# Cross-attention and routed FFN block: layer norm shifts moved to GpSimd, routing intermediates moved to PSUM, attention loop written out

**Profiler page.** How to read it: one execution, slowest core, us unless ns; L and a number is a source line. 1 busy time by engine, 2 the same in 40 slices (tenths; PEclk the granted TensorE clock), 3 DMA queues, 4 the chain that set the end, 5 groups by cost and what they waited for, 6 DMA issues and landing times.

```text
span 295.4 us, 5940 instructions
## 1 busy us (share of the span) xinstructions
PE 246.9 (84%) x1587; PEld 220.5 (75%) x1588; DVE 208.5 (71%) x468; ACT 113.7 (38%) x281; POOL 164.8 (56%) x138
## 2 busy tenths in 40 slices
PE   7995988884998779899087999899999999999900
PEld 7884767662876668777065899899999999999800
DVE  3879899959999869894999477745555555555416
ACT  2421142324225354231225594445555555555200
POOL 7745569897356798669840477763323323323310
PEclk9988799998579996999655699999999999999965
DMA  5979980000000001000011213232111111000049
GB/s 151 280 207 407 265 330 2 3 1 0 0 3 0 18 9 36 9 0 18 18 36 37 61 51 103 82 109 76 43 48 41 45 50 53 27 18 24 9 149 278
DMA packets 22506, 22.88 MB, mean 77 GB/s; under 512 B 2717, under 2 KB 17985, under 8 KB 22355
## 3 DMA queue, kind: packets, MB, share of 16 engines
q1 hardware_dynamic: 18700, 17.30, 19.7%
q0 software_dynamic: 2528, 4.77, 4.9%
q10 hardware_dynamic: 1254, 0.55, 0.8%
HBM read 16.26 MB, written 6.80 MB: 78 GB/s over the span
## 4 chain that ended last, share of the span: by engine, by line
PE 53%; DVE 14%; issue 11%; POOL 10%; ACT 5%; DMA 4%; SPq 0%; ACTq 0%; POOLq 0%; DVEq 0%
PE bank L857 19%; PE bank L775 10%; PE bank L874 9%; POOL sums_in L310 5%; DVE shift L1062 3%; POOL routed L511 3%; PE bank L700 3%; DVE bank L990 2%; DMA sums_in<-expert_out 2%; DVE qk L1021 2%; PE bank L772 2%; PE bank L794 2%; POOL rstd L473 1%; PE bank L796 1%; PE bank L795 1%
## 5 line engine op out<-in xcount | busy, mean ns | idle before, releaser
L310 POOL TENSOR_TENSOR sums_in<-sums_in,ctx_ig 128x2048 f32<-128x2048 f32 x15 | 67.6, 4503 | 27.0 <-ACT sums_in L572 26.9
L525 POOL DMA_INDIRECT expert_out<-yo,xs x39 | 37.8, 970 | 56.5 <-DVE yo L1214 53.7
L775 PE MATMUL bank<-qk,ident 128*128 128x256 f32 x256 | 65.7, 416 | 0.0
L775 PEld LDWEIGHTS bank<-qk,ident 128*128 128x128 f32 x256 | 54.8, 214 | 9.4
L857 PE MATMUL bank<-xsT,g_tile 128*128 128x128 f32 x312 | 42.4, 280 | 0.6 <-issue 0.6
L857 PE MATMUL bank<-xsT,v_tile 128*128 128x128 f32 x312 | 41.6, 277 | 0.0
L874 PE MATMUL bank<-w_sb,ctx_sb 128*128 x312 | 41.4, 276 | 0.0
L990 DVE TENSOR_REDUCE bank<-sums_in 128x144 f32<-128x2304 f32 x16 | 40.8, 2552 | 0.1
L1204 DVE TENSOR_TENSOR ctx_sb<-bank,ctx_sb 128x512 f32<-128x512 f32 x39 | 26.9, 690 | 18.2 <-PE bank L857 17.8
L511 POOL DMA_INDIRECT routed<-rows,pos x32 | 31.7, 990 | 14.3 <-issue 13.0
L857 PEld LDWEIGHTS bank<-xsT,g_tile 128*128 128x128 f32 x312 | 38.8, 195 | 0.9 <-ACT g_tile L665 0.8
(11 more groups left out here) (163 smaller groups left out, 325.7 us busy)
## 6 DMA issues: line engine op xcount, KB each, us to landing
xs<-routed SPq DMA_DIRECT2D x39, 65.0 KB, 1.9
g_sb<-in_L_ffn_w_dram SPq DMA_DIRECT2D x1, 2048.0 KB, 11.8
g_scale<-in_L_ffn_s_dram SPq DMA_DIRECT2D x1, 2048.0 KB, 16.3
v_sb<-in_L_ffn_wv_dram SPq DMA_DIRECT2D x1, 2048.0 KB, 26.8
sums_in<-expert_out SPq DMA_DIRECT2D x3, 512.0 KB, 4.8
x_sb<-in_x_dram SPq DMA_DIRECT2D x4, 256.0 KB, 6.0
ctx_sb<-in_ctx_dram SPq DMA_DIRECT2D x4, 256.0 KB, 6.3
out_dram<-x_sb SPq DMA_DIRECT2D x3, 256.0 KB, 2.9
```

The source lines that it names most:

```text
L310: return eng.tensor_tensor(pv[:, b, :, :].rearrange("p (h i) g -> p h i g", h=H), probs[:, b, :, :].unsqueeze(2).to_broadcast([P, H, HD, H ...
L525: pool.indirect_dma_start(out=expert_out[:, :], out_offset=bass.IndirectOffsetOnAxis(ap=xs_i[:, t % XB, P:P + 1], axis=0), in_=yo[:, t % X ...
L775: mm = nc.tensor.matmul(bank[2 + b][:, 0:H * H], ident[:, :], qk[:, b, i, :], start=False, stop=(i == HD - 1))
```

**Starting point.**

| what | before |
|---|---|
| device time, median of 3 | 294.7 us |
| profiled execution, its own time | 297.16 us |
| its span | 295.4 us |
| busy: PE / DVE / ACT / POOL | 246.9 / 208.5 / 113.7 / 164.8 us |
| chain that ended last: PE / DVE / issue / POOL | 53 / 14 / 11 / 10% |

**Computes.**

```python
def _layernorm(x, axis=-1, eps=1e-05):
    m = jnp.mean(x, axis=axis, keepdims=True)
    v = jnp.var(x, axis=axis, keepdims=True)
    return (x - m) / jnp.sqrt(v + eps)
...
    # attention, H = 16 heads of 8 channels, D_K = D_V = 64
    Q_ = Qr @ Wq + bq
    K_ = Kr @ Wk + bk
    V_ = Vr @ Wv + bv
    scores = jnp.einsum('blhk,blgk->blhg', Q_, K_) / jnp.sqrt(jnp.float32(D_K))
    attn = jax.nn.softmax(scores, axis=-1)
    x = jnp.einsum('blhg,blgv->blhv', attn, V_)
    return x.reshape(B, L, H * D_V) @ Wo + bo
...
    # FFN, E = 8 experts, K = 2, F = 512
    logits = jnp.dot(x.astype(jnp.float32), router_w)
    probs = jax.nn.softmax(logits, axis=-1)
    expert_gate, expert_index = jax.lax.top_k(probs, K)
    v = _selected_matmul(xb, wv, sv, one_hot)
    y = jax.nn.gelu(_selected_matmul(xb, w, s, one_hot))
    out = _selected_matmul(v * y, w1, s1, one_hot)
    out = jnp.sum(expert_gate.reshape(B, S, K, 1) * out.reshape(B, S, K, Dm), axis=2)
...
x = x + attention(_layernorm(x), ctx, ctx, ...)
x = x + ffn(_layernorm(x), ...)
```

**Patch.** The shift of both layer norms is computed on GpSimd, right behind the power, in two more small operations each; DVE's operations for it are gone. The mean and variance of the second norm get a place per tile instead of per group. Small intermediates of the routing (and a copy of the expert numbers and of the largest logit) live in the upper half of PSUM bank 7, in place of SBUF; the sum of the two picks becomes a reduce, and places and counts on bank 7 are ordered by two moved or added waits. The loop over g = 1, 2 is written out.

```diff
+        expert_col, best = in_bank7(G, E), in_bank7(G)
+        r_sum, r_inv = in_bank7(G), in_bank7(G)
+        group_sum, slot, place = in_bank7(E), in_bank7(G, E), in_bank7(TOP, G)
...
-            for g in (-1, 0):
-                for j in range(G):
-                    step(g, j)
-            with eng.Fori(1, NG - 1) as g:
+            for g in range(-1, NG - 1):
                 for j in range(G):
                     step(g, j)
...
                     pool.tensor_tensor(rstd[:, at], vtmp[:, at], minus_half[:, at], ALU.pow).then_inc(ln1_rstd, 1)
+                    pool.wait_ge(ln1_rstd, g + 1)
+                    pool.tensor_tensor(vtmp[:, at], mv[:, at, 0], rstd[:, at], ALU.mult).then_inc(ln1_centre, 1)
+                    pool.wait_ge(ln1_centre, g + 1)
+                    pool.tensor_tensor(shift[:, at], ones[:, at], vtmp[:, at], ALU.subtract).then_inc(ln1_shift, 1)
 
                 def second_rstd(n):
+                    at = slice(n * G, n * G + G)
                     pool.wait_ge(mv2_ready, n * G + G)
-                    pool.tensor_tensor(vtmp2[:, :], mv2[:, :, 1], eps[:, 0:G], ALU.add).then_inc(eps2_ready, 1)
+                    pool.tensor_tensor(vtmp2[:, :], mv2[:, at, 1], eps[:, 0:G], ALU.add).then_inc(eps2_ready, 1)
                     pool.wait_ge(eps2_ready, n + 1)
                     pool.tensor_tensor(rstd2[:, :], vtmp2[:, :], minus_half[:, 0:G], ALU.pow).then_inc(rstd2_ready, 1)
+                    pool.tensor_tensor(centre2[:, :], mv2[:, at, 0], minus_one[:, :], ALU.mult).then_inc(centre2_ready, 1)
+                    pool.wait_ge(rstd2_ready, n + 1)
+                    pool.wait_ge(centre2_ready, n + 1)
+                    pool.tensor_tensor(shift2[:, :], centre2[:, :], rstd2[:, :], ALU.mult).then_inc(shift2_ready, 1)
...
                     pe.wait_ge(carry_ready, groups)
+                    pe.wait_ge(pos_ready, groups + 1)
                     nc.tensor.matmul(bank[7][:, 128:128 + E], ones[:, :], carry[:, :], start=True, stop=True).then_inc(counts_psum, 1)
...
-                def shifts(g):
-
-                    at = slice(g * G, g * G + G)
-                    dve.wait_ge(ln1_rstd, g + 1)
-                    dve.wait_ge(ln1_mv, g * G + G)
-                    v.scalar_tensor_tensor(shift[:, at], mv[:, at, 0], -1.0, rstd[:, at], ALU.mult, ALU.mult).then_inc(ln1_centre, 1)
-                    dve.wait_ge(ln1_centre, g + 1)
-                    v.tensor_scalar(shift[:, at], shift[:, at], 1.0, None, ALU.add).then_inc(ln1_shift, 1)
...
-                        if isinstance(t, int) and t == 0:
-                            for n in range(1, NG):
-                                shifts(n)
...
-                    if a := group_at(g, j, NORM):
-                        n, = a
-                        dve.wait_ge(rstd2_ready, n + 1)
-                        v.scalar_tensor_tensor(shift2[:, :], mv2[:, :, 0], -1.0, rstd2[:, :],
-                                               ALU.mult, ALU.mult).then_inc(shift2_ready, 1)
-                        dve.wait_ge(shift2_ready, n + 1)
-
...
                         dve.wait_ge(route_step, n * CHAIN + 4)
+                        v.tensor_copy(best, top8[:, :, 0]).then_inc(route_step, 1)
                         v.tensor_tensor(r2[:, :, 0:E], logits, wide(top8[:, :, 0])([P, G, E]), ALU.subtract)
-                        v.tensor_tensor(r2[:, :, E:], top8[:, :, 0:TOP], wide(top8[:, :, 0])([P, G, TOP]),
+                        dve.wait_ge(route_step, n * CHAIN + 5)
+                        v.tensor_tensor(r2[:, :, E:], top8[:, :, 0:TOP], wide(best)([P, G, TOP]),
                                         ALU.subtract).then_inc(logits_shifted, 1)
...
-                        v.tensor_tensor(pick[:, :, :, :], expert_no[:, :, :].unsqueeze(1).to_broadcast([P, TOP, G, E]),
+                        v.tensor_tensor(pick[:, :, :, :], expert_col.unsqueeze(1).to_broadcast([P, TOP, G, E]),
...
-                        v.tensor_tensor(picked[:, :, :], pick[:, 0, :, :], pick[:, 1, :, :], ALU.add).then_inc(picked_ready, 1)
+                        v.tensor_reduce(picked[:, :, :].rearrange("p t e -> p (t e)"),
+                                        pick[:, :, :, :].rearrange("p k t e -> p (t e) k"), AX_X, ALU.add).then_inc(picked_ready, 1)
...
+                        dve.wait_ge(rank_psum, n + 1)
                         dve.wait_ge(logits_exp, n + 1)
-                        v.tensor_reduce(r_sum[:, :], r3[:, :, 0:E], AX_X, ALU.add)
+                        v.tensor_reduce(r_sum, r3[:, :, 0:E], AX_X, ALU.add)
...
-                        v.tensor_reduce(place[:, :, :], slot_of[:, :, :, :], AX_X, ALU.add).then_inc(route_step, 1)
+                        v.tensor_reduce(place, slot_of[:, :, :, :], AX_X, ALU.add).then_inc(route_step, 1)
```

More of the change, by code:

```diff
@@ L61, in xattn_moe_kernel, with in_bank7 @@
         bank = [stack.enter_context(nc.psum_tensor(f"bank{i}", [P, 512], F32)) for i in range(8)]
+        halves = {"at": 256}
+        def in_bank7(*shape):
+            many = 1
+            for n in shape:
+                many *= n
+            at = slice(halves["at"], halves["at"] + many)
+            halves["at"] += many
+            assert halves["at"] <= 512
+            if len(shape) == 1:
+                return bank[7][:, at]
+            return bank[7][:, at].rearrange("p (a b) -> p a b", a=shape[0])
+        expert_col, best = in_bank7(G, E), in_bank7(G)
+        r_sum, r_inv = in_bank7(G), in_bank7(G)
+        group_sum, slot, place = in_bank7(E), in_bank7(G, E), in_bank7(TOP, G)
         routed = nc.dram_tensor("routed", [ROWS, ROWW], F32, kind="Internal").ap()
@@ L123, in xattn_moe_kernel @@
         stats2 = sb("stats2", [P, G, 6])
-        mv2 = sb("mv2", [P, G, 2])
+        mv2 = sb("mv2", [P, NT, 2])
         vtmp2 = sb("vtmp2", [P, G])
+        centre2 = sb("centre2", [P, G])
+        minus_one = sb("minus_one", [P, G])
         rstd2 = sb("rstd2", [P, G])
@@ L136, in xattn_moe_kernel @@
         r3 = sb("r3", [P, G, E + TOP])
-        r_sum = sb("r_sum", [P, G])
-        r_inv = sb("r_inv", [P, G])
         pick = sb("pick", [P, TOP, G, E])
         picked = sb("picked", [P, G, E])
-        group_sum = sb("group_sum", [P, E])
         carry = sb("carry", [P, E])
-        slot = sb("slot", [P, G, E])
         slot_of = sb("slot_of", [P, TOP, G, E])
-        place = sb("place", [P, TOP, G])
         pos_of = [sb(f"pos{b}", [P, TOP, G], I32) for b in range(2)]
@@ L212, in xattn_moe_kernel @@
         st2_ready, w1_scaled, g_scaled = sem("st2_ready"), sem("w1_scaled"), sem("g_scaled")
-        mv2_ready, eps2_ready, rstd2_ready, shift2_ready = (
-            sem(n) for n in ("mv2_ready", "eps2_ready", "rstd2_ready", "shift2_ready"))
+        mv2_ready, eps2_ready, rstd2_ready, centre2_ready, shift2_ready = (
+            sem(n) for n in ("mv2_ready", "eps2_ready", "rstd2_ready", "centre2_ready", "shift2_ready"))
         xn2_ready, carry_ready, meta_ready = sem("xn2_ready"), sem("carry_ready"), sem("meta_ready")
@@ L236, in xattn_moe_kernel @@
         pair_sum, fin_ready, stored = sem("pair_sum"), sem("fin_ready"), sem("stored")
-        POOL_SET, EPS_SET = 16, 7
+        POOL_SET, EPS_SET = 17, 8
         SHARE = E * FC // (G * (NG - 2))
@@ L278, in group_at, with inner @@
             return None if isinstance(n, int) and not 0 <= n < NG else (n,)
+        def inner(g):
+            return 1 <= g < NG - 1
         def last_group(n):
@@ L432, in _ @@
                 built(pool.memset(minus_half[:, :], -0.5))
+                built(pool.memset(minus_one[:, :], -1.0))
                 built(pool.memset(eps[:, :], EPS))
@@ L587, in step @@
                         turned(NG - 2)
-                    if (a := group_at(g, j, LOGITS)) and not isinstance(g, int):
+                    if (a := group_at(g, j, LOGITS)) and inner(g):
                         logits_exponentials(a[0])
-                    if not isinstance(g, int):
+                    if inner(g):
                         share = (g - 1) * (G * SHARE) + j * SHARE
@@ L624, in step @@
                         nc.scalar.copy(rows[:, :, :, P + 1], gates[:, :, :]).then_inc(meta_ready, 1)
-                    if (a := group_at(g, j, LOGITS)) and isinstance(g, int):
+                    if (a := group_at(g, j, LOGITS)) and not inner(g):
                         if last_group(a[0]):
@@ L947, in _ @@
                 ins.then_inc(setup_dve, 1)
-                shifts(0)
                 dve.wait_ge(setup_pe, 2)
@@ L971, in output_projection @@
                     v.tensor_copy(out_bias[0:HD, :], bank[7][0:HD, P:2 * P])
+                    v.tensor_copy(expert_col, expert_no[:, :, :])
                     v.tensor_copy(o_proj[:, :], bank[7][:, 0:P])
                     v.tensor_copy(sv_col[:, :], bank[6][:, 0:E * FC]).then_inc(sv_ready, 1)
-                CHAIN = 13
+                CHAIN = 14
                 def step(g, j):
@@ L1002, in normalised @@
```

(31 more changed lines are left out.)

**Effect.** Run time went down by 4.2%.

The changed kernel takes 282.18 us (median of 4, 281.35 to 282.56) against 294.44 us: a ratio of 0.9575, with a 95% interval of 0.9536 to 0.9613. Executions of one kernel fall into faster and slower ones here; medians and ranges in this text are over all of them, ratios and their intervals over the faster ones alone. On a second occasion it took 282.62 us beside 294.91 us. The profiled execution of the kernel before took 297.16 us, 2.7 us over its median, so its trace (span 295.4 us) and the one after (280.1 us) lie 15.3 us apart where the medians lie 12.3 us apart.

A forecast was written before the change was run, and what follows sets the result against it. The Vector engine's in-order stream was taken to bound attention. Holds removed (16.9 us) plus the power wait (about 3 us), less added operations (0.6 and 0.4 us), net about 19 us, taken as 16: 278.7 us, range 271 to 288.

The forecast's parts named there:

- The three holds of the shifts lie on the path, 4.3 us each: Attention: shift operations held by GpSimd multiplies cost 4.3 us at the start and 4.3 us each at norms of groups 0, 2.
- 2.6 and 1.4 us at the first routing: First routing: removing holds gains 2.6 us, plus about 1.4 us for the two pick operations behind it.
- A less idle TensorE may keep its clock: Attention stage: TensorE, idle less often, may keep its clock; no size given.
- VectorE no longer waits for the power, about 3 us: Layer norms of three groups: the Vector engine's wait for the 1.05 us power goes, gaining about 3 us.
- Some of about 19 us is given back, to ScalarE; 16 us are left: Whole kernel: net about 19 us if all lands; ScalarE, copying between stages, gives some back; 16 us taken.
- Two more GpSimd operations ahead of the last scatters, 0.6 us: Last group: two added GpSimd operations of some 0.3 us each, ahead of the scatters, cost 0.6 us in full.
- The way to slower, new copies and reduces held in turn: Four groups: maximum's copy and reduces held 4.4 us each, GpSimd adds 2.4 us: about 299 us; slower given 0.04.
- VectorE paces attention, 6.5 us of work in 6.75 us: Attention stage: the Vector engine's in-order stream, about 6.5 us of work per 6.75 us tile period, sets the pace.

**Why the prediction was right, and where its terms were off.**

The main cause: in the kernel before, VectorE operations of 4 to 64 elements a partition, all of whose operands lay in SBUF, were held until a multiply running on GpSimd had ended. Three operations of the layer norms' shifts took 4.4 us each in place of some 0.16, and three of the first routing took 4.0 us together more than usual. The first of the shifts, and two of the routing (held by GpSimd's product of weights and scales, g_sb, two of 1.25 us each), before:

```profile
20.85 4.50 POOL L310 TENSOR_TENSOR sums_in<-sums_in,ctx_ig 128x2048 f32<-128x2048 f32 x1 [1.83 <-ACT sums_in L572]
20.96 4.42 DVE L931 TENSOR_SCALAR shift<-shift 128x4 f32<-128x4 f32 x1
...
82.87 2.49 POOL L493 TENSOR_TENSOR g_sb<-g_sb,g_scale 128x512 f32<-128x512 f32 x2
83.54 0.68 DVE L1082 TENSOR_TENSOR pick<-expert_no,order 128x64 f32<-128x64 f32 x1
84.25 1.16 DVE L1086 TENSOR_TENSOR picked<-pick 128x32 f32<-128x32 f32 x1
```

The change takes these holds out. What shows it is the kernel whose shifts stayed on VectorE, in their old place and behind the old wait, with the mean read from PSUM: it took 286.07 us beside 294.9 us, and each shift 0.16 us. With the routing in PSUM too it took 280.90 us, where the full change, which moves the shifts to GpSimd, took 282.62 us beside it. So the move to GpSimd isn't needed for the gain. The loop, which both of these kernels have written out, showed none alone: 297.46 us, the shortest execution 292.44 us, beside 294.9 us.

The prediction forecast 278.7 us (271 to 288), faster; 282.18 us was measured. The mechanism held; the gain was 12.3 us where 16 us were forecast. The steps and times below are counted from the start of one tile's subtraction of the maxima to that of another (16 tiles, 0 to 15). Point by point:

- *The three holds of the shifts lie on the path, 4.3 us each.* Right where they stand. The stretch with the first hold (tile 0 to 2) shrank by 4.17 us; the steps with the norms of groups 0 and 2 shrank by 6.25 and 6.29 us, the hold and the wait ahead of it together. But of the last 6.29 us 4.49 us were lost again right behind that step, so that 1.8 us of it were kept (below).
- *2.6 and 1.4 us at the first routing.* Right as a sum beside the rest: the step from tile 7 to 8 shrank by 3.85 us. But it isn't a term of its own. With the routing in PSUM alone that step shrank by 1.8 us, because VectorE then waited 1.97 us for TensorE's scores, which took 5.25 us at a mean granted clock of 0.69 behind a gap of 4.0 us that the held shift had left in TensorE's work. With the shifts on GpSimd and no longer held, leaving the routing in SBUF cost 4.3 us there (12.78 against 8.44 us).
- *A less idle TensorE may keep its clock.* It did: the mean granted clock from tile 0 to 15 rose from 0.87 to 0.94, and in the step of the first routing from 0.62, part of it at the lower of its two levels, to 1.00, so that TensorE was busy there for 8.0 us in place of 11.7. The forecast had no term for it.
- *VectorE no longer waits for the power, about 3 us.* This term fell. The local gain is real, 1.9 to 2.0 us at two norms, but it isn't kept: with the shifts, and the wait, put back on VectorE and the mean read from PSUM the whole kernel was not slower (280.90 us beside 282.62). The waits of VectorE, before and after, us in all, times, longest:

```profile
DVE shift L1062 <- POOL rstd L473: 9.8, 4, 3.1
```

```profile
DVE bank L1007 <- POOL sums_in L326: 9.3, 7, 2.3
```

The wait of 9.8 us for the power became one of 9.3 us for GpSimd's multiply, whose product VectorE reduces next. In the kernel with the shifts put back it is the first wait again, and the second is gone:

```profile
DVE shift L1089 <- POOL rstd L491: 9.7, 4, 3.1
```

```profile
DVE bank L1014 <- POOL sums_in L328: 0.2, 1, 0.2
```

- *Some of about 19 us is given back, to ScalarE; 16 us are left.* From tile 0 on the traces gained 21.4 us in five stretches of attention and lost 6.3 us in two; with 0.5 us gained behind them and 0.3 us lost ahead of tile 0 that makes 15.3 us. The medians differ by 12.3 us. So the forecast gain was 3.7 us too large. The 3 us to be given back were a round figure without a row; something was given back, but twice as much, and GpSimd had the largest part in it. The largest loss, 4.5 us, lies between tile 15 and the last group's scatters. The two timelines there, before:

```profile
151.72 2.28 DVE L310 TENSOR_TENSOR sums_in<-sums_in,ctx_ig 128x2048 f32<-128x2048 f32 x1
...
156.06 0.17 DVE L1156 SCALAR_TENSOR_TENSOR row_off<-tile_no,tile_row 128x9 int32<-128x9 f32 x1
...
157.25 9.62 SPq L378 DMA_DIRECT2D xs<-routed  x9
```

and after:

```profile
126.75 4.48 POOL L326 TENSOR_TENSOR sums_in<-sums_in,ctx_ig 128x2048 f32<-128x2048 f32 x1
...
131.26 2.56 DVE L1007 TENSOR_REDUCE bank<-sums_in 128x144 f32<-128x2304 f32 x1 [2.21 <-POOL sums_in L326]
131.40 1.07 POOL L537 DMA_INDIRECT routed<-rows,pos  x1 [0.17 <-issue]
...
134.42 2.28 DVE L326 TENSOR_TENSOR sums_in<-sums_in,ctx_ig 128x2048 f32<-128x2048 f32 x1
...
135.33 2.21 POOL L537 DMA_INDIRECT routed<-rows,pos  x1 [0.31 <-issue]
...
138.75 0.17 DVE L1166 SCALAR_TENSOR_TENSOR row_off<-tile_no,tile_row 128x9 int32<-128x9 f32 x1
...
139.12 0.97 POOL L537 DMA_INDIRECT routed<-rows,pos  x1 [0.31 <-issue]
...
142.53 9.24 SPq L394 DMA_DIRECT2D xs<-routed  x9
```

Before, VectorE's table of rows (row_off) came last, and the experts' first rows were loaded 1.0 us after it. After, VectorE has first waited 2.2 us for the multiply, and then the load stands 3.6 us behind the table: group 1's scatters, queued behind that multiply on GpSimd, end last. The loss adds up, by the starts of VectorE's operations: 2.0 us from tile 15's subtraction to VectorE's own multiply, which are that wait; 1.4 us between the last tile's output (z) and its statistics, where TensorE transposes the late rows first; 1.0 us from there to the scatter, which is what GpSimd's two new operations and their waits take. GpSimd is the new bound of this stretch. The kernel with the shifts put back on VectorE, reading the mean from PSUM, bears out the first part: there the same reduce waits 0.17 us for the multiply, and the stretch takes 20.71 us against 23.47 us, but the step ahead of it, where VectorE waits for the power, takes 8.34 us against 6.35 us. Both together take 31.62 us before, 29.82 us with the change and 29.05 us in that kernel.

- *Two more GpSimd operations ahead of the last scatters, 0.6 us.* 0.96 us: with the change the first scatter came 2.20 us after the power began (149.90 to 152.10 us), in the kernel before 1.24 us (165.67 to 166.91 us), and with the shifts back on VectorE 1.24 us again.
- *The way to slower, new copies and reduces held in turn.* It did not happen: the copy from SBUF into PSUM took 0.167 us in the mean, also under a running multiply, and the reduce of the picks 0.22 us. The 299 us given for it don't come out of its terms as they stand: four times 4.4 us and 2.4 us on 294.7 us make 314.7 us.
- *VectorE paces attention, 6.5 us of work in 6.75 us.* The trace has VectorE busy for 6.2 us in these steps, TensorE for 5.9.

What stays open: why the steps between the norms differ by 0.6 us (6.13 or 6.75 us) from kernel to kernel, where the 1.8 us lost from tile 8 to 14 went, and why the kernel before spreads by up to 3%.

**What to carry to other kernels.**

When a small VectorE operation takes microseconds, look at what GpSimd ran at that moment: if both end together, give the operation one operand (or the only one) in PSUM before you move it to another engine. Price the holds by the step they lie in, and ask what comes last once they are gone: here the wait for one GpSimd operation turned into a wait for the next, and of 6.3 us gained at the last hold 4.5 us were lost behind it in GpSimd's queue.

**What the runs showed of the hardware.**

The hold is whole, not a slowdown: the shift that began at 65.33 us ended with the multiply, at 69.78 and 69.77 us. The Trainium skill, page "SBUF — State Buffer", section "Who interferes with whom", says that a VectorE instruction with two SBUF inputs contends with a GpSimd instruction that reads SBUF, over a port pair that the two share, and that whoever issues first has the pair for the whole instruction while the other fully blocks; the trace agrees, 4.45 of 4.50 us, and so does the case with one operand in PSUM (0.16 us). A shift's add with a single SBUF input and a constant was held as well, 4.42 us; the Trainium skill counts tensor_scalar, in the same section, among the operations that can contend.

Not forecast was the other direction. In the change VectorE's own multiply of two SBUF operands (134.42 to 136.70 us) lay across a scatter issued by GpSimd, and that took 2.21 us in place of 0.97; it ended 0.84 us after the multiply (135.33 to 137.54 us). In the kernel with the shifts on VectorE from PSUM and the routing in PSUM the same meeting took 2.48 us:

```profile
131.84 2.28 DVE L328 TENSOR_TENSOR sums_in<-sums_in,ctx_ig 128x2048 f32<-128x2048 f32 x1
132.48 2.48 POOL L529 DMA_INDIRECT routed<-rows,pos  x1 [0.30 <-issue]
```

It too ended 0.84 us after the multiply. In the kernel before, a scatter was 0.79 us under way when the multiply began, and took its usual 0.97 us. That the multiply held the scatter is read from these ends; no kernel here kept the two apart and changed nothing else.
